# A router exponential moved on ScalarE, and two of eight feature sums moved into the next image's pixel loop

## The chip, the cores and the metric

One core of a Trainium2 chip runs the whole program. The metric is device time in microseconds, the median over several executions. TensorE (PE) multiplies and transposes, VectorE (DVE), ScalarE (ACT) and GpSimd (POOL) do the rest, and SyncE (SP) issues most of the transfers.

## The reference

32 images of 256 channels and 64 x 64 pixels go through a tokenizer, an attention layer and a mixture of six experts, with a layer norm behind each of the last two:

```python
reduce_feats = x.mean((3, 5))                       # 4 x 4 pixels to one token: 256 tokens an image
q = ln(reduce_feats) @ Wq.T                         # one query a token
kv = ln(pixels) @ Wkv.T                             # 16 keys and values a token
h = reduce_feats + softmax(q k) v @ proj.T + proj_b
h = layernorm(h + attention(h))                     # 8 heads over the 256 tokens, with a gate
rh = relu(h @ router_w1 + router_b1)
logits = softmax(rh @ router_w2 + router_b2)        # 6 experts
top_w, top_i = top_k(logits, 2)
weights = softmax(top_w)
h = layernorm(h + sum of the two experts' outputs, weighted)
```

## The kernel before, in words

The first part of the program goes over the images, the second over tiles of rows sorted by expert; the change touches the first part alone. There every engine has its own program, an `image(t, a, r)` that works on three images at once: the tokenizer of image t, the attention of image a = t - 1 and the routing of image r = t - 2. Images 2 to 29 are a hardware loop; 0, 1, 30, 31 and two more calls stand written out. The order in each program is set by hand, and semaphores tie the engines together. An engine does its instructions in the written order, so that one that waits holds all behind it.

An image on TensorE: eight steps of `make_g` (the score weights G, two matmuls each, into the banks of `G_BANKS` in turn), with the attention's first matmuls between them (`turn_h0`, `attn_gate`, `turn_n`, `attn_q`). Step i from 3 on needs the copy of step i - 3 out of its bank. ScalarE makes these copies (`take_gs`), but for steps 5 and 7, which VectorE makes (`G_DVE`, `take_g`). Then comes the loop over 16 pairs of pixel groups (`PAIRS`): `turn_pair` transposes, `score_pair` scores, and `attn_scores` of the eight heads stand at pairs 3, 4, 5, 6, 7, 9, 10 and 12 (`SCORE_SLOTS`). The first `turn_pair` needs the copies of steps 6 and 7. After the loop `attn_out` uses v_scaled, which VectorE makes at pairs 11 and 15 (`scale_v`). The tail pools the pixels, makes the next image's queries (`make_q`, `stack_q`, which needs VectorE's `q_low`), projects to h0, and ends with the router of image a: `turn_h1`, `router`, `logits`.

The router's softmax is in two parts. VectorE ends an image with `softmax_logits(a)`, which subtracts the largest logit (L1146). ScalarE takes the exponential of it (`exp_route(a, 0)`, L857) as the last instruction of the same image. VectorE begins the next image with `norm_h0` (the normed h0 tokens, for `turn_n`) and `compare` (L1151 to L1159), which needs that exponential; then come copy 5, `rank_experts`, copy 7 and `choose`. `exp_route(r, 1)`, the exponential of the second softmax, stands in the pixel loop.

`sum_feats` (L934) sums the 16 pixels of each token, in eight pieces an image, out of two buffers (`feats_pixels`). In image t VectorE makes all eight sums of image t + 2, in its tail, between the softmax of the scores, `q_low`, the attention's last steps and `take_h0`. In image 0 the sums of image 1 stand in the pixel loop too. SyncE loads a piece when the sum two before it is done (`load_feats`). Its order for an image is: four quarters of the pixels (`load_quarter`, each when the scores of the image before have used that quarter), the last six pieces of the next image, the first two pieces of the one after, then six fills of the sorted rows (`fill`). At the start it also stores the expert weights that GpSimd splits (`move_splits`, L312); GpSimd's last five splits stand in image 0 ahead of the root that h0's norm needs (`h0_parts`).

Of the kernel before, what the change touches and what calls it, by code (L numbers as in the profile page):

```python
# [25 lines left out]
def build(nc, x, wq_t, wkv, proj_t, wqkv_t, wgate_t, wfinal_t, vecs, ident_in, masks_in,  # L26
# [21 lines left out]
    E6 = EXPERTS  # L48
# [16 lines left out]
    def at(index, per, n):  # L65

        return index * per + n

    def wait(eng, sem, value):

        if not (isinstance(value, int) and value <= 0):
            eng.wait_ge(sem, value)
# [34 lines left out]
    with ExitStack() as whole:  # L107
# [70 lines left out]
        with ExitStack() as one:  # L178
# [98 lines left out]
            SPLITS = (6, 10, 13)  # L277
            FEATS = QUARTERS * CH
# [7 lines left out]
            def _(sp):  # L286
# [6 lines left out]
                def load_feats(t, ahead, steps):  # L293

                    for k in steps:
                        wait(sp, feats_summed, at(t, FEATS, ahead * FEATS + k - 1))
                        sp.dma_start(XF[:, k % 2, :], x_img[ahead:][t, :, k % CH, k // CH * QP:(k // CH + 1) * QP]).then_inc(feats_loaded[k % 2], 16)
# [6 lines left out]
                def load_raw(i):  # L304
                    if i >= RAW_SLOTS:
                        sp.wait_ge(weight_split, 2 * (i - RAW_SLOTS + 1))
                    w = (ew1, ew2, ew3)[i % 3][i // 3]
                    sp.dma_start(raw_slots[i % RAW_SLOTS], w.rearrange("(c p) n -> p c n", p=P)).then_inc(raw_loaded[i % RAW_SLOTS], 16)

                def store_split(i):  # L310
                    sp.wait_ge(weight_split, 2 * (i + 1))
                    sp.dma_start(split_dram[i // 3, i % 3], split_slots[i % 2].bitcast(F32)).then_inc(split_stored[i % 2], 16)  # L312
# [19 lines left out]
                def move_splits(steps):  # L332
                    for i in steps:
                        store_split(i)
                        if i + RAW_SLOTS < 3 * E6:
                            load_raw(i + RAW_SLOTS)
# [11 lines left out]
                load_quarter(1, 2)  # L348
                load_quarter(1, 3)
                load_feats(0, 2, range(2, FEATS))  # L350
                load_feats(0, 3, range(0, 2))
                move_splits(range(SPLITS[2], 3 * E6))
                sp.wait_ge(spare_stored, 16)
                for h in range(TOK // LOC):
                    sp.dma_start(sorted_dram[E6 * REGION + h * LOC:E6 * REGION + (h + 1) * LOC, :].rearrange(
# [373 lines left out]
            def _(act):  # L729
# [125 lines left out]
                def exp_route(r, n):  # L855
                    wait(act, rt_shifted, at(r, 2, n + 1))
                    act.activation(EL, EL, ACT.Exp).then_inc(rt_exped, 1)  # L857

                def take_gs(t, steps):
                    for i in steps:  # L860
                        if i not in G_DVE:
                            take_g(t, i)

                def take_zs(t, steps):
                    for i in steps:
                        take_z(t, i)

                def image(t, a, r, more=True, after=True):
                    T, B, ROUTE = t is not None, a is not None, r is not None
                    if T: take_gs(t, range(0, 2))  # L870
                    if B: take_h(a)
                    if T: take_gs(t, range(2, 4))
                    if T: take_gs(t, range(4, 6))
                    if B: take_gate(a)
                    if B: take_n(a)
                    if T: take_gs(t, range(6, 8))
                    for p in range(PAIRS):
                        if T: take_xt(t, p)
                        if B:
                            if p == 0: take_attn_q(a)  # L880
                            if p == 1: take_attn_k(a)
                            if p - 1 in SCORE_SLOTS: exp_attn(a, SCORE_SLOTS.index(p - 1))
                        if ROUTE and p == 0: exp_route(r, 1)
                        if T and p == 12: exp_scores(t, 0)
                    if T:
                        if more: take_r(t + 1)
                        take_zs(t, range(0, 2))
                        exp_scores(t, 1)
                        take_zs(t, range(2, 3))
                        if more: take_qn(t + 1)  # L890
                        take_zs(t, range(3, 4))
                        if more: take_q(t + 1)
                        take_zs(t, range(4, 6))
                        if more: take_qs(t + 1, 0)
                        take_zs(t, range(6, 8))
                    if B: take_h1(a)
                    if T:
                        take_agg(t)
                        if more: take_qs(t + 1, 2)
                    if B:  # L900
                        take_router(a)
                        exp_route(a, 0)

                take_r(0)
                take_qn(0)
# [16 lines left out]
            def _(dve):  # L922
# [6 lines left out]
                def sum_feats(t, steps):  # L929

                    for k in steps:
                        wait(dve, feats_loaded[k % 2], at(t - 1, 16 * QUARTERS, 16 * (k // CH + 1)))
                        wait(dve, r_turned, at(t, 1, 0))
                        dve.tensor_reduce(R[:, k % CH, k // CH * LPQ:(k // CH + 1) * LPQ], XF[:, k % 2, :].rearrange(  # L934
                            "p (l n) -> p l n", n=N2), AX.X, ALU.add).then_inc(feats_summed, 1)
# [260 lines left out]
                def image(t, a, r, more=True, after=True):  # L1196
                    T, B, ROUTE = t is not None, a is not None, r is not None
                    if T: tstep.start(t)
                    if B: astep.start(a)
                    if B: norm_h0(a, t)  # L1200
                    if ROUTE: compare(r)
                    if T: take_g(t, G_DVE[0])
                    if ROUTE: rank_experts(r)
                    if T: take_g(t, G_DVE[1])
                    if ROUTE: choose(r)
                    for p in range(PAIRS):
                        if T and p == 10: scale_scores(t, 0)
                        if T and p == 12: softmax_shift(t, 0)
                        if T and p == 13: softmax_divide(t, 0)
                        if B and p - 1 in SCORE_SLOTS: max_attn(a, SCORE_SLOTS.index(p - 1))  # L1210
                        if T:
                            if p in (5, 9, 13): take_scores(t, (p - 5) // 4)
                        if B and p == 15: scale_v(a, 1)
                        if T:
                            pixel_stats(t, p)
                            if p == 14: take_probs(t, 0)
                            if not B and p < FEATS: sum_feats(t + 1, range(p, p + 1))
                        if B:
                            if p == 2: take_v(a)
                            if p == 11: scale_v(a, 0)  # L1220
                        if ROUTE:
                            if p == 1: weigh(r)
                            if p == 3: place(r)
                    if T:
                        take_scores(t, QUARTERS - 1)
                        if more: stats_r(t + 1)
                        scale_scores(t, 1)
                    if B:
                        gate_out(a, 0)
                        gate_out(a, 1)  # L1230
                    if T:
                        if more: norm_q(t + 1)
                        softmax_shift(t, 1)
                        if after: sum_feats(t + 2, range(0, 1))
                        softmax_divide(t, 1)
                        if after: sum_feats(t + 2, range(1, 2))
                        take_probs(t, 1)
                        if after: sum_feats(t + 2, range(2, 4))
                        if more: q_low(t + 1)
                    if B:  # L1240
                        add_attn(a)
                        stats_attn(a)
                    if T:
                        if after: sum_feats(t + 2, range(4, 5))
                        if more: take_qs(t + 1, 1)
                    if B: norm_u(a)
                    if T:
                        if after: sum_feats(t + 2, range(5, FEATS))
                        if more: take_qs(t + 1, 3)
                        take_h0(t)  # L1250
                        stats(H0, LH, amv, tstep, h0_var)
                        tstep.finish()
                    if B:
                        astep.finish()
                        softmax_logits(a)
# [601 lines left out]
```

## Time and profile before

| | us |
|---|---|
| median of 3 runs | 3060.36 (3057.97 to 3061.3) |
| profiled execution, its own time | 3060.05 |
| its span | 3058.0 |
| TensorE busy | 2670.3 (87%) |
| VectorE busy | 2186.7 (72%) |
| ScalarE busy | 1447.9 (47%) |
| GpSimd busy | 1302.5 (43%) |

The span runs from the first to the last instruction of the profiled execution. Each engine's busy time is a share of it; a busy TensorE is not TensorE at its peak, since its matmuls are pipelined. The mean granted clock of TensorE is 0.929 of full speed.

### The profile page before, as it was taken

What the parts mean: (1) busy time and instruction counts of PE and PEld (TensorE: products, weight loads), DVE (VectorE), ACT (ScalarE), POOL (GpSimd) and SP (SyncE); (2) the same over time, 40 slices, a digit from 0 to 9 for tenths busy, and PEclk for the clock granted to TensorE, in tenths of its full rate; (3) what the DMA queues carried; (4) which work ended last, traced back from release to release, by engine and by line L of the source; (5) the groups of instructions that cost most, each with busy time, mean ns of one, the idle gap of its engine ahead of it and who ended that gap; (6) DMA issues with size and microseconds to landing.
All of it is one profiled execution on the core that took longest, in us unless ns stands there. A gap on an engine that the chain in (4) does not pass through costs nothing. (4 is left out here: it accounts for less than half of the span.)

```text
span 3058.0 us, 60954 instructions
## 1 busy us (share of the span) xinstructions
PE 2670.3 (87%) x19420; PEld 2375.2 (78%) x19420; DVE 2186.7 (72%) x5313; ACT 1447.9 (47%) x3197; POOL 1302.5 (43%) x1954
## 2 busy tenths in 40 slices
PE   3689999999999999999999999999999994999970
PEld 2678888888888888888888888888888883877860
DVE  4567777777777777777777777777777554777765
ACT  0345444444444444444445545454445432665654
POOL 2344444444444444444444444444444332566565
PEclk9689999999999999999999999999999887999995
DMA  6554444444444444444444444444443302777858
GB/s 206 192 189 139 142 143 142 141 141 142 141 141 138 141 142 142 140 141 142 141 145 144 144 144 138 138 138 138 138 138 124 127 8 86 262 274 268 268 199 335
DMA packets 158413, 484.78 MB, mean 159 GB/s; under 512 B 24224, under 2 KB 63648, under 8 KB 154016
## 3 DMA queue, kind: packets, MB, share of 16 engines
q1 hardware_dynamic: 129744, 438.11, 43.5%
q0 software_dynamic: 13248, 36.72, 3.1%
q10 hardware_dynamic: 15344, 9.00, 1.0%
q8 instruction: 39, 0.64, 0.1%
q14 instruction: 38, 0.31, 0.0%
HBM read 428.69 MB, written 110.76 MB: 176 GB/s over the span
## 5 line engine op out<-in xcount | busy, mean ns | idle before, releaser
L731 ACT ACTIVATE score_weights_or_pooled<-bank 128x512 f32<-128x512 f32 x448 | 348.2, 826 | 419.2 <-PE bank L539 406.5
L509 PE MATMUL bank<-score_weights_or_pooled,x_image 128*128 128x64 f32 x4096 | 518.0, 271 | 3.1 <-DVE h_turned L1042 3.1
L1037 DVE BATCH_NORM_STATS2 bn_pixels<-x_turned 128x6 f32<-128x256 f32 x1024 | 380.4, 416 | 179.6 <-ACT x_turned L731 169.0
L509 PEld LDWEIGHTS bank<-score_weights_or_pooled,x_image 128*128 128x128 f32 x4096 | 503.5, 194 | 3.3 <-DVE h_turned L1042 3.3
L539 PEld LDWEIGHTS bank<-attn_spread,x_turned 128*128 128x128 f32 x4096 | 488.8, 198 | 16.0 <-issue 9.8
L539 PE MATMUL bank<-attn_spread,x_turned 128*128 128x64 f32 x4096 | 493.3, 280 | 0.3 <-POOL attn_spread L1341 0.3
L731 ACT ACTIVATE x_turned<-bank 128x512 f32<-128x512 f32 x512 | 306.3, 598 | 366.6 <-PE bank L498 362.4
L934 DVE TENSOR_REDUCE feats<-feats_pixels 128x64 f32<-128x1024 f32 x248 | 301.6, 1216 | 223.9 <-DMA feats_pixels<-in_x 223.9
L498 PE MATMUL bank<-ident,x_image 128*128 128x128 f32 x2048 | 315.1, 277 | 1.3 <-DVE score_weights_or_pooled L1031 1.3
L498 PEld LDWEIGHTS bank<-ident,x_image 128*128 128x128 f32 x2048 | 254.0, 147 | 36.9 <-issue 8.4
L1341 POOL TENSOR_TENSOR attn_spread<-attn_scaled,pixel_token_mask 128x512 f32<-128x512 f32 x128 | 165.4, 1311 | 274.1 <-DVE attn_scaled L1075 274.1
L618 PE MATMUL bank<-k,q_masked 128*128 128x256 f32 x1024 | 276.6, 393 | 3.6 <-ACT attn_exp L844 3.5
L844 ACT ACTIVATE attn_exp<-bank,minus_max 128x256 f32<-128x256 f32 x512 | 237.9, 473 | 83.2 <-DVE minus_max L1101 83.2
L1350 POOL TENSOR_TENSOR q_masked<-aggregated,head_mask 128x256 f32<-128x256 f32 x256 | 147.5, 613 | 275.8 <-ACT aggregated L822 275.8
L1308 POOL TENSOR_TENSOR rstd_pixels<-var_pixels,minus_half 128x8 f32<-128x8 f32 x128 | 210.9, 1648 | 10.0
L479 PE MATMUL bank<-q_stacked,wk_stacked 128*128 128x256 f32 x512 | 130.3, 361 | 91.5 <-ACT score_weights_or_pooled L731 91.3
L1736 POOL DMA_INDIRECT expert_sums<-y,row_ids x148 | 143.4, 969 | 156.0 <-DVE row_ids L1672 116.7
L1101 DVE TENSOR_REDUCE minus_max<-bank 128x2 f32<-128x512 f32 x256 | 174.7, 683 | 20.7 <-PE bank L618 17.3
L618 PEld LDWEIGHTS bank<-k,q_masked 128*128 128x128 f32 x1024 | 175.0, 191 | 18.7 <-ACT attn_exp L844 5.5
L1308 POOL TENSOR_TENSOR rstd_attn<-mean_var_attn,minus_half 128x2 f32<-128x2 f32 x32 | 22.3, 696 | 358.9 <-DVE mean_var_attn L105 358.9
L479 PEld LDWEIGHTS bank<-q_stacked,wk_stacked 128*128 128x128 f32 x512 | 88.2, 220 | 111.6 <-ACT score_weights_or_pooled L731 104.3
L1031 DVE COPY score_weights_or_pooled<-bank 128x512 f32<-128x512 f32 x64 | 70.7, 1105 | 102.8 <-PE bank L479 99.4
(265 smaller groups left out, 5471.8 us busy)
## 6 DMA issues: line engine op xcount, KB each, us to landing
x_image<-in_x SPq DMA_DIRECT2D x128, 1024.0 KB, 5.3
feats_pixels<-in_x SPq DMA_DIRECT2D x248, 512.0 KB, 4.3
layer_weights<-expert_weights_split SPq DMA_DIRECT2D x111, 512.0 KB, 6.1
rows_by_expert<-spare_rows SPq DMA_DIRECT2D x206, 264.0 KB, 4.4
rows<-rows_by_expert SPq DMA_DIRECT2D x37, 528.0 KB, 6.9
sums<-expert_sums SPq DMA_DIRECT2D x8, 2048.0 KB, 23.4
expert_weights_split<-q_masked SPq DMA_DIRECT2D x18, 512.0 KB, 3.0
out_dram<-sums ACTq DMA_DIRECT2D x8, 1024.0 KB, 5.6
```

The costliest lines, as they stand in the source:

```text
L479: last = mm(halved(G_BANKS[i % 3])[:, j, :], WKs[:, h, c * P:(c + 1) * P], QS[:, h, :], start=True, stop=True)
L498: last = pe.transpose(halved(p % 2)[:, j, c * P:(c + 1) * P], pixels(c, 2 * p + j), ident[:, :])
L509: last = mm(banks[2 + q % 2][:, (g % GPQ) * SH:(g % GPQ + 1) * SH], pixels(c, g), G[:, c, g * LPG:(g + 1) * LPG, :], start=(c == 0), stop= ...
L539: last = mm(banks[i % 2][:, (g % GPQ) * SH:(g % GPQ + 1) * SH], XT[:, g, c * P:(c + 1) * P], A[:, g, :, :], start=True, stop=True)
L618: last = mm(halved(6 + h % 2)[:, i, :], QM[:, h, i * P:(i + 1) * P], K[:, h // HPC, :], start=True, stop=True)
L731: return act.activation(out, in_, ACT.Copy)
L844: act.activation(EX[:, h, i, :], halved(6 + h % 2)[:, i, :], ACT.Exp, bias=nmax[:, h, i:i + 1], accum_out=esum[:, h, i:i + 1]).then_inc(as ...
L934: dve.tensor_reduce(R[:, k % CH, k // CH * LPQ:(k // CH + 1) * LPQ], XF[:, k % 2, :].rearrange("p (l n) -> p l n", n=N2), AX.X, ALU.add).t ...
L1037: dve.bn_stats(st[:, 2 * p + j, :], XT[:, 2 * p + j, :]).then_inc(stats_done, 1)
L1101: dve.tensor_reduce(nmax[:, h, :], halved(6 + h % 2), AX.X, ALU.max, negate=True).then_inc(as_max, 1)
L1308: pool.tensor_tensor(out, var, halves[:, 0:out.shape[1]], ALU.pow).then_inc(signal, 1)
L1341: pool.tensor_tensor(A[:, g, :, :], PR[:, g, :].unsqueeze(2).to_broadcast([P, GPQ, LPG, HEADS]), pixmask[:, :].rearrange("p (l h) -> p l h ...
```

## The change

The first softmax's exponential goes from the end of ScalarE's image to the next image, behind the copies of steps 0 to 3 (the fourth score weight copy). VectorE's sums 6 and 7 of an image's eight go from the tail of one image to pairs 6 and 7 of the next one's pixel loop; sums 2 to 5 are spread over the places of the tail. At the start SyncE's last weight stores go ahead of two loads that now wait for sums of the next pixel loop.

```diff
                 load_feats(0, 2, range(2, FEATS))
+                move_splits(range(SPLITS[2], 3 * E6))
                 load_feats(0, 3, range(0, 2))
-                move_splits(range(SPLITS[2], 3 * E6))
...
                     if T: take_gs(t, range(2, 4))
+                    if ROUTE: exp_route(r, 0)
                     if T: take_gs(t, range(4, 6))
...
                         take_router(a)
-                        exp_route(a, 0)
...
                             if p == 14: take_probs(t, 0)
-                            if not B and p < FEATS: sum_feats(t + 1, range(p, p + 1))
+                            if not B and p < 6: sum_feats(t + 1, range(p, p + 1))
+                            if more and p in (6, 7): sum_feats(t + 1, range(p, p + 1))
...
                         take_probs(t, 1)
-                        if after: sum_feats(t + 2, range(2, 4))
+                        if after: sum_feats(t + 2, range(2, 3))
                         if more: q_low(t + 1)
                     if B:
                         add_attn(a)
                         stats_attn(a)
                     if T:
-                        if after: sum_feats(t + 2, range(4, 5))
+                        if after: sum_feats(t + 2, range(3, 4))
                         if more: take_qs(t + 1, 1)
                     if B: norm_u(a)
                     if T:
-                        if after: sum_feats(t + 2, range(5, FEATS))
+                        if after: sum_feats(t + 2, range(4, 6))
                         if more: take_qs(t + 1, 3)
```

## Rows read from the trace of the kernel before

**Rows 1.** Timeline of TensorE, end of one image: start, us, line, count [idle <-releaser].

```profile
1451.48 0.61 PE L647 MATMUL bank<-router_w,router_values 128*128 128x6 f32 x4 [0.56 <-ACT router_values L853]
...
1456.53 0.80 PE L479 MATMUL bank<-q_stacked,wk_stacked 128*128 128x256 f32 x2 [2.83 <-ACT score_weights_or_pooled L731]
...
1458.08 3.32 PE L582 MATMUL bank<-h_turned,w_gate 128*128 128x256 f32 x8
...
1464.74 0.63 PE L498 MATMUL bank<-ident,x_image 128*128 128x128 f32 x4
```

**Rows 2.** Timeline of ScalarE, same stretch.

```profile
1454.90 0.21 ACT L857 ACTIVATE route_scratch<-route_scratch 128x12 f32<-128x12 f32 x1 [3.47 <-DVE route_scratch L1146]
```

**Rows 3.** Windows: us, busy PE, PEld, DVE, ACT, POOL, then granted clock, DMA.

```profile
1453.70:1456.50 2.80, 0.00 (x0) 0.00 (x0) 2.11 (x10) 1.33 (x3) 1.89 (x3) 0.58 1.02 367
...
2440.20:2450.20 10.00, 7.95 (x45) 6.63 (x46) 7.50 (x28) 7.55 (x11) 3.35 (x5) 1.00 0.00 1
```

**Rows 4.** Timeline of all engines where image 0 goes over into image 1.

```profile
173.30 0.82 PE L479 MATMUL bank<-q_stacked,wk_stacked 128*128 128x256 f32 x4
...
173.93 2.09 ACT L731 ACTIVATE score_weights_or_pooled<-bank 128x512 f32<-128x512 f32 x2 [1.84 <-PE bank L479]
...
174.88 0.61 POOL L1297 CAST q_masked<-attn_exp 128x512 fp32r<-128x512 f32 x1 [17.83 <-DMA expert_weights_split<-q_masked]
...
176.50 1.99 PE L582 MATMUL bank<-h_turned,w_gate 128*128 128x256 f32 x8
...
183.84 1.12 PE L564 MATMUL bank<-ident,qn_tokens 128*128 128x128 f32 x4 [5.11 <-DVE qn_tokens L1090]
```

**Rows 5.** Timeline of TensorE where image 30 goes over into image 31.

```profile
2440.20 0.61 PE L647 MATMUL bank<-router_w,router_values 128*128 128x6 f32 x4 [0.56 <-ACT router_values L853]
...
2450.17 0.60 PE L498 MATMUL bank<-ident,x_image 128*128 128x128 f32 x4
```

**Rows 6.** Timeline of ScalarE, same stretch as rows 5.

```profile
2441.85 2.04 ACT L731 ACTIVATE score_weights_or_pooled<-bank 128x512 f32<-128x512 f32 x2
...
2444.22 3.01 ACT L731 ACTIVATE score_weights_or_pooled<-bank 128x512 f32<-128x512 f32 x3
```

**Rows 7.** Timeline of VectorE, three steps of compare, same stretch as rows 1.

```profile
1456.51 0.15 DVE L1151 TENSOR_REDUCE route_scratch<-route_scratch 128x2 f32<-128x12 f32 x1
...
1457.39 0.75 DVE L1157 TENSOR_TENSOR route_scratch<-route_scratch 128x72 f32<-128x72 f32 x1
1458.06 0.22 DVE L1158 TENSOR_TENSOR route_scratch<-route_scratch 128x72 f32<-128x72 f32 x1
```

**Rows 8.** Timeline of GpSimd, same stretch as rows 1.

```profile
1456.51 1.53 POOL L1362 TENSOR_TENSOR h_twice_b<-h_twice_b,b_final_row 128x256 f32<-128x256 f32 x2
```

**Rows 9.** Timeline of VectorE, copies 5 and 7, same stretch as rows 5.

```profile
2446.64 1.14 DVE L1031 COPY score_weights_or_pooled<-bank 128x512 f32<-128x512 f32 x1 [1.31 <-PE bank L479]
...
2448.40 1.09 DVE L1031 COPY score_weights_or_pooled<-bank 128x512 f32<-128x512 f32 x1
```

**Rows 10.** Waits in 300 to 2300: us in total, times, longest.

```profile
PE bank L454 <- DVE q_low L1022: 4.4, 18, 0.4
```

**Rows 11.** Timeline of VectorE, sixth and eighth sum in image 0's tail.

```profile
161.04 1.22 DVE L934 TENSOR_REDUCE feats<-feats_pixels 128x64 f32<-128x1024 f32 x1 [0.58 <-DMA feats_pixels<-in_x]
...
166.67 1.22 DVE L934 TENSOR_REDUCE feats<-feats_pixels 128x64 f32<-128x1024 f32 x1 [1.61 <-DMA feats_pixels<-in_x]
```

**Rows 12.** Timeline of VectorE, second and last wait of a pixel loop's second half.

```profile
1482.86 0.69 DVE L1101 TENSOR_REDUCE minus_max<-bank 128x2 f32<-128x512 f32 x1 [0.38 <-PE bank L618]
...
1489.62 0.75 DVE L1037 BATCH_NORM_STATS2 bn_pixels<-x_turned 128x6 f32<-128x256 f32 x2 [0.33 <-ACT x_turned L731]
```

**Rows 13.** Timeline of TensorE, second half of attn_out behind that loop.

```profile
1498.85 1.07 PE L630 MATMUL bank<-attn_exp,v_scaled 128*32 128x256 f32 x16 [0.48 <-DVE v_scaled L1109]
```

**Rows 14.** Timeline of SyncE's queue: first start and length of a run of issues.

```profile
1400.41 21.98 SPq L290 DMA_DIRECT2D x_image<-in_x  x4
1431.31 20.65 SPq L297 DMA_DIRECT2D feats_pixels<-in_x  x8
```

## The prediction, made before the changed kernel had run

> **What bounds the kernel now.** I read the page first (TensorE busy 87% of the span, no other engine above 72%), then the timelines of one image on every engine, the granted clock over the same stretch, the waits, SyncE's queue, and last the two ends of the image loop, where the same code runs under other conditions. Inside an image TensorE runs almost without a gap. What it loses, it loses where one image ends and the next begins. Count time there from L, the start of the router's logits matmuls: L is 1451.48, and the first pixel transpose of the next image starts at 1464.74, 13.26 us later [rows 1]. In between lies one idle time of 2.83 us, before the fourth step of make_g, released by a ScalarE copy. That copy was late because ScalarE sat 3.47 us before the router's exponential, which stands ahead of all score weight copies and waits for VectorE's L1146 [rows 2]; VectorE is late because of the feats sums in its tail. The idle has a second price: the granted clock of that stretch is 0.58 [rows 3], and the eight gate matmuls behind it take 3.32 us, at the 1.2 GHz level; the same eight at 2.4 GHz take 1.99 us [rows 4].
>
> There is a picture of this boundary without late sums: image 30 sums nothing, so the boundary into image 31 has VectorE early and the old place of the exponential. There L is 2440.20 and the first transpose starts at 2450.17: 9.97 us, with a granted clock of 1.00 throughout [rows 3, 5].
>
> **The exponential.** Nothing is added or removed: one 0.21 us instruction moves. The first copy no longer waits for VectorE. make_g's first pair starts as the logits end, 0.5 us after L (they take 0.61 and overlap) [rows 5], and a copy that waits for nothing else starts 0.63 us after such a pair, as 173.30 and 173.93 show [rows 4]; so the first copy starts at L+1.1. From the first copy to the start of the third is 2.37 us (the h0 copy lies between), and two more take 2 x 1.00 [rows 6]; the exponential starts at L+5.5 and VectorE can go on at L+5.7. Against image 31, where the first copy started at L+1.65 [rows 6], ScalarE's later copies gain 0.55 us less 0.12 for the exponential's own slot (it overlaps its neighbour).
>
> The move has a cost: compare now waits for it on VectorE, and behind compare stand the two copies that VectorE makes itself (steps 5 and 7), and the first pixel transpose waits for step 7. Compare takes 1.98 us from L1151's start to L1159's end in the boundary of before, but L1157 takes 0.75 us and L1158, of the same shape, 0.22 [rows 7]; L1157 runs beside a GpSimd add, and L1158 starts as that ends [rows 8]. GpSimd's adds are over by L+4.6 when VectorE's tail is early, so compare should miss them. Bounds: 1.30 us (L1157 as L1158, L1153 shorter by the same kind of wait) and 1.98. Then copy 5 and the ranking, 1.76, and copy 7, 1.09 [rows 9], with 0.1 for the last semaphore: the transpose starts at L+9.95 to L+10.6. TensorE itself is free at 9.97 - 0.43 = L+9.5, so VectorE ends last. I take L+10.2, nearer to the short compare, since the long one shows its cause beside it: a gain of 3.06 us a boundary, bounds 2.66 and 3.31. The Trainium skill has a rule for this ("SBUF — State Buffer", section "SBUF: two separate sides"): a VectorE operation with two SBUF inputs and a GpSimd operation exclude one another for a whole instruction. By it compare takes the short time and the transpose would start at L+9.95, some 7 us less over the run; by the long row it would start at L+10.6, some 12 us more. The trace agrees [rows 7, 8], but no run here shows compare in its new place.
>
> Does the exponential get its input in time? Its input was ready at L+3.4 even with the late tail [rows 2], so the forecast holds though the tail should stay as late as now. The exponential of the second softmax, the prefix matmuls and the scatter come behind compare with microseconds to spare.
>
> **The sums in the tail.** Six instead of eight, and SyncE's loads with them: a load waits for the sum two before it, so the last sums stood waiting for transfers. Now q_low comes after the third sum and not the fourth, and the h1 rows one sum earlier. TensorE waits for q_low 4.4 us in 27 images [rows 10], 0.16 each; I take 0.15, bounds 0 and 0.3. The rest of the shorter tail only makes h0 and its norm early, and these are no longer what ends last.
>
> **The two sums in the pixel loop.** Each is 1.22 us [rows 11], and a following instruction starts some 0.08 us before its predecessor's end (L1157 to L1158) [rows 7]: 2.28 us are added at pairs 6 and 7. From there to the end of the loop VectorE has four waits of 0.33 to 0.38 us [rows 12]; with the lost overlap of 0.08 they absorb 4 x 0.43 = 1.7 us. So VectorE ends the loop 0.6 us later. On the way nothing is starved: pair 8 has no scores, so the exponentials that come later are still over 1 us ahead of the scores that need them. But at the end TensorE already waits 0.48 us for v_scaled before the second half of attn_out [rows 13], so the 0.6 lands there in full. Bounds: 0 and 2.28 (nothing absorbed). The sums read one SBUF operand and run at 1.22 us everywhere they stand now, beside GpSimd too.
>
> **SyncE's queue.** The last two feats loads of an image wait for those two sums, and the six fills and the next image's quarters queue behind them: the fills go from the boundary to the second half of the loop, and the first two quarters are held back some 9 us. The quarters are needed only at the next boundary, and the last one is issued where it is now, so I cost this at nothing; its cover is the time between the last quarter (1422.4) and the first feats load of the tail (1431.31) [rows 14].
>
> **The first boundary.** move_splits no longer waits for sums 6 and 7 of image 0: its first store may go when the sixth sum ends, at 162.26, not the eighth, at 167.89, 5.6 us earlier [rows 11]. GpSimd waits 17.83 us for that store, and its root for h0 stands behind the splits; TensorE then idles 5.11 us for the normed tokens [rows 4]. I take 5.5 us, bounds 3 and 8 (q_low is early there too).
>
> **The sum.** Per boundary 3.06 + 0.15 - 0.60 = 2.61 us. There are 29 such (images 1 to 29 into the next; into 31 there is nothing to gain, and image 30 has slack for its sums): 75.7. With 5.5 at the start: 81 us. The profiled execution took 3060.05 us (span 3058.0 and 2.05 around it), the median of the runs is 0.3 above: 2979 us.
>
> **The rivals.**
> A. The forecast, 2979, own range 2953 to 3005: chance 0.70.
> B. VectorE becomes the loop's bound. It has little idle left there, and if each sum delays an exponential that TensorE waits for, the 2.28 is paid in full: 3.06 + 0.15 - 2.28 = 0.93, 27 + 5.5 us, 3027. Against it: the four waits, and slots 8 and 11, which hold no scores. 0.10.
> C. The clock still falls. TensorE keeps four or five gaps of 0.3 to 0.7 us at the boundary instead of one of 2.83; at 1.2 GHz gate and attn_q take 1.3 us more each (3.32 against 1.99, [rows 1, 4]); half of it lies beside VectorE's chain, and the transpose starts at L+11.7: 13.26 - 11.7 + 0.15 - 0.6 = 1.1 us a boundary, 3022. Against it: the boundary into image 31 has such gaps too and keeps the clock [rows 3]. 0.10.
> D. Slower: the third feats sum of the tail waits for its transfer. Fills and four quarters are now issued in one run. Ended one behind another (the fills over by 1417, then 4 x 5.3 us of landing) they are done at 1438 instead of 1428, and a load issued at 1431.3 lands 6 to 7 us late. q_low has 2.7 us to spare; the rest, about 4, stalls stack_q: 2.6 - 4 = -1.4 a boundary, 3095 with the start's gain. It decides from 5.3 us of delay on. Against it: a quarter's transfer occupies the engines for some 2.7 us of its 5.3, and the fills landed in one run too. 0.06.
> E. Within 0.2% (6 us, about what a measurement of this kernel can tell from no change): the idle before make_g's fourth step only moves to the first transpose, which starts near L+12.8; the gain left equals the loop's 0.6, and the start alone remains: 3055. From L+12.8 on the move of the exponential is worth nothing; that takes a fourth copy 2.6 us later than worked out. 0.04.
>
> **How the numbers follow.** Faster: A, B and C, 0.90. Same: E, 0.04. Slower: D, 0.06. D and E lie outside the range with a part of A's fast end; the range takes in B and C: 2953 to 3030.
>
> **What the profile after would show.** Right: ScalarE without the 3.5 us before L857, which stands behind the fourth copy; no idle over 1 us on TensorE between logits and first transpose, this stretch about 10.2 us with VectorE's copy 7 as the last releaser; the eight gate matmuls in 2 us and a granted clock of 1.00; two sums in the loop and 1.1 us before the second half of attn_out instead of 0.48; the fills beside the loop; the first boundary's 5.11 us gone or below 1. Wrong: idle on TensorE in the score slots (B), a clock of 0.5 in the boundary (C), a sum of the tail waiting several us for DMA and stack_q behind it (D).

## The result, and the profile after

The changed kernel took 2971.98 us (median of 4 runs, 2948.65 to 2979.42) against 3060.83 of the kernel before beside it: a ratio of 0.970, 95% interval 0.964 to 0.975. The forecast was 2979, range 2953 to 3030. The profiled execution took 2979.42 us (span 2977.4, 80.6 less than before) and is the slowest of the four runs; the terms of the sum did not all come out as forecast. Positions below count from L again, the start of the router's logits matmuls; the third column is the median over the images of the hardware loop, worked out from TensorE's timelines.

| term, us | forecast | measured |
|---|---|---|
| boundary, L to first pixel transpose | 13.26 to 10.2, gain 3.06 | 13.22 to 9.90, gain 3.32 |
| loop, first to second half of attn_out | 0.60 lost | 1.56 to 2.41, 0.85 lost |
| tail, second half of attn_out to the aggregate matmuls | gain 0.15 | 21.51 to 21.11, gain 0.40 |
| one image in all | gain 2.61 | 75.06 to 72.23 (means), gain 2.83 |
| start, first L | gain 5.5 | 250.67 to 255.61, 4.94 lost |

At the first L the changed kernel was 4.94 us behind. The 28 images from there to the end of the hardware loop gained 79.3, image 30 another 4.1, and the rest of the program, from the boundary into image 31 on, another 2.2: the 80.6 of the spans. The forecast had 5.5 at the start and 75.7 behind it; measured were a loss of 4.9 and a gain of 85.6. That the whole came out on the forecast is luck: an error of some 10 us at the start and one of some 10 us the other way behind it cancelled.

TensorE at one boundary of the changed kernel, from its timeline:

```profile
1411.35 0.61 PE L647 MATMUL bank<-router_w,router_values 128*128 128x6 f32 x4 [0.56 <-ACT router_values L853]
...
1413.71 0.50 PE L479 MATMUL bank<-q_stacked,wk_stacked 128*128 128x256 f32 x2 [0.39 <-ACT score_weights_or_pooled L731]
1414.66 0.50 PE L479 MATMUL bank<-q_stacked,wk_stacked 128*128 128x256 f32 x2 [0.45 <-ACT score_weights_or_pooled L731]
1415.09 2.00 PE L582 MATMUL bank<-h_turned,w_gate 128*128 128x256 f32 x8
...
1419.14 1.99 PE L582 MATMUL bank<-normed_turned,w_qkv 128*128 128x256 f32 x8 [0.64 <-ACT normed_turned L731]
1421.22 0.63 PE L498 MATMUL bank<-ident,x_image 128*128 128x128 f32 x4
```

ScalarE and VectorE in the same stretch, from their timelines:

```profile
1412.53 2.08 ACT L731 ACTIVATE score_weights_or_pooled<-bank 128x512 f32<-128x512 f32 x2 [1.24 <-PE bank L479]
...
1416.72 0.23 ACT L857 ACTIVATE route_scratch<-route_scratch 128x12 f32<-128x12 f32 x1
```

```profile
1412.68 0.17 DVE L1146 TENSOR_TENSOR route_scratch<-route_scratch 128x12 f32<-128x12 f32 x1
...
1417.00 0.17 DVE L1151 TENSOR_REDUCE route_scratch<-route_scratch 128x2 f32<-128x12 f32 x1 [2.42 <-ACT route_scratch L857]
...
1417.68 0.22 DVE L1157 TENSOR_TENSOR route_scratch<-route_scratch 128x72 f32<-128x72 f32 x1
1417.82 0.23 DVE L1158 TENSOR_TENSOR route_scratch<-route_scratch 128x72 f32<-128x72 f32 x1
...
1418.19 1.08 DVE L1031 COPY score_weights_or_pooled<-bank 128x512 f32<-128x512 f32 x1
...
1419.99 1.08 DVE L1031 COPY score_weights_or_pooled<-bank 128x512 f32<-128x512 f32 x1
```

The 2.83 us of [rows 1] is 0.39, the 3.47 us before L857 [rows 2] is gone, and the gate matmuls take 2.00 us instead of 3.32. The first copy starts at L+1.18 (forecast L+1.1), the exponential at L+5.37 (L+5.5), long after its input (L1146 at 1412.68, L+1.33), and L1157 takes 0.22 us instead of 0.75 [rows 7].

The loop: the two sums on VectorE's timeline, and the second half of attn_out on TensorE's, to be held against [rows 12, 13].

```profile
1437.20 1.20 DVE L934 TENSOR_REDUCE feats<-feats_pixels 128x64 f32<-128x1024 f32 x1
...
1439.58 1.20 DVE L934 TENSOR_REDUCE feats<-feats_pixels 128x64 f32<-128x1024 f32 x1
...
1446.99 0.75 DVE L1037 BATCH_NORM_STATS2 bn_pixels<-x_turned 128x6 f32<-128x256 f32 x2 [0.32 <-ACT x_turned L731]
```

```profile
1456.20 1.07 PE L630 MATMUL bank<-attn_exp,v_scaled 128*32 128x256 f32 x16 [1.34 <-DVE v_scaled L1109]
```

SyncE's queue from its timeline, for [rows 14]: fills (L302) and quarters (L290) now go out in the second half of the loop.

```profile
1441.53 3.94 SPq L302 DMA_DIRECT2D rows_by_expert<-spare_rows  x6
1445.77 8.19 SPq L290 DMA_DIRECT2D x_image<-in_x  x4
```

The start, on GpSimd's and TensorE's timelines, against [rows 4]; the last row is attn_out in image 1:

```profile
171.23 0.61 POOL L1298 CAST q_masked<-attn_exp 128x512 fp32r<-128x512 f32 x1 [12.54 <-DMA expert_weights_split<-q_masked]
```

```profile
180.04 1.12 PE L564 MATMUL bank<-ident,qn_tokens 128*128 128x128 f32 x4 [7.21 <-DVE qn_tokens L1090]
...
220.07 1.07 PE L630 MATMUL bank<-attn_exp,v_scaled 128*32 128x256 f32 x16 [2.06 <-DVE v_scaled L1109]
```

Windows of the same profile: us, busy TensorE (matmuls), granted clock, DMA share, GB/s.

```profile
1411.00:1422.00 11.00, 9.09 (x50) 1.00 0.00 0
...
200.00:220.00 20.00, 18.01 (x156) 1.00 0.64 215
220.00:240.00 20.00, 19.93 (x100) 0.57 0.83 314
```

The boundary has its full clock, where 0.58 stood before [rows 3]. The normed tokens of image 0 come 3.8 us earlier (180.04 against 183.84), but behind the 2.06 us before attn_out's second half the clock goes to half from about 221.8 to 238.7 us, and that loses more than the start had gained. How much of the 3.8 us is the change's own, this pair of profiles does not show: in the kernel before, TensorE's clock was at half from 157 to 171 us, in image 0, and in the profile here from 143 to 153.

### The profile page after: what moved, and what is told of

It reads as the page before. It is cut to its first block and busy times, and to the rows that moved or that the text cites. A ratio compares the mean times of both kernels' runs of the same rounds, so it can differ in the third digit from the quotient of the medians.

```text
span 2977.4 us, 60954 instructions
## 1 busy us (share of the span) xinstructions
PE 2617.3 (88%) x19420; PEld 2333.3 (78%) x19420; DVE 2155.5 (72%) x5313; ACT 1430.0 (48%) x3197; POOL 1301.2 (44%) x1954
## 5 line engine op out<-in xcount | busy, mean ns | idle before, releaser
L539 PEld LDWEIGHTS bank<-attn_spread,x_turned 128*128 128x128 f32 x4096 | 495.1, 200 | 16.2 <-POOL attn_spread L1342 9.5
L539 PE MATMUL bank<-attn_spread,x_turned 128*128 128x64 f32 x4096 | 499.3, 282 | 0.7 <-POOL attn_spread L1342 0.7
L479 PE MATMUL bank<-q_stacked,wk_stacked 128*128 128x256 f32 x512 | 121.8, 331 | 28.3 <-ACT score_weights_or_pooled L731 28.0
L1380 POOL DMA_INDIRECT rows_by_expert<-h_rows,row_index x128 | 127.0, 992 | 40.2 <-issue 40.2
L582 PE MATMUL bank<-normed_turned,w_qkv 128*128 128x256 f32 x512 | 125.2, 388 | 19.8 <-ACT normed_turned L731 19.8
```

The lines of the kernel that those rows point to most:

```text
L539: last = mm(banks[i % 2][:, (g % GPQ) * SH:(g % GPQ + 1) * SH], XT[:, g, c * P:(c + 1) * P], A[:, g, :, :], start=True, stop=True)
```

## The experiments

**The exponential alone.** The kernel before with one line moved; all eight sums stay in the tail.

```diff
                     if T: take_gs(t, range(2, 4))
+                    if ROUTE: exp_route(r, 0)
...
                         take_router(a)
-                        exp_route(a, 0)
```

> The kernel before with the exponential alone moved behind the fourth score weight copy; all eight sums stay in the tail. Theory 1 (either part alone removes the boundary's idle; the sums in the pixel loop then only cost): boundary from the logits matmuls to the first pixel transpose 9.9 to 10.2 us although VectorE's tail stays 2 us late, 0.48 us before the second half of attn_out as before, no stretch of half clock in image 1; period near 71.8 us, about 2957 us. Rival (both parts are needed: VectorE's late tail makes the normed tokens and compare late): boundary 11.5 us or more, period above 73 us, 3010 to 3030 us.

2962.62 us, ratio 0.967 (0.965 to 0.970); the changed kernel beside it on the same chip had 0.972 (0.971 to 0.974). TensorE's timeline:

```profile
1045.20 0.61 PE L647 MATMUL bank<-router_w,router_values 128*128 128x6 f32 x4 [0.56 <-ACT router_values L853]
...
1055.25 0.63 PE L498 MATMUL bank<-ident,x_image 128*128 128x128 f32 x4 [0.18 <-DVE score_weights_or_pooled L1031]
```

The boundary is 10.05 us here, 10.16 in the median, the period 72.04, the idle before attn_out's second half 0.5. The rival is refuted: the exponential gets its input in time although VectorE's tail stays late, as the forecast had argued. One moved line gives the whole gain.

**The sums alone.** The changed kernel with the exponential back at its old place.

```diff
-                    if ROUTE: exp_route(r, 0)
...
                         take_router(a)
+                        exp_route(a, 0)
```

> The changed kernel with the exponential put back at the end of ScalarE's image; the two sums stay in the pixel loop. Theory 1: VectorE is early, the exponential no longer waits, the boundary is that into image 31 of the kernel before (9.97 us), 1.3 us before the second half of attn_out; period 72.3 us, 2975 to 2990 us. Rival (both parts are needed: ScalarE still waits over 1 us for the shifted logits): first copy after L+2.3, boundary 11 us or more, above 3010 us.

3017.45 us, ratio 0.985 (0.983 to 0.987): where the rival had it (above 3010). ScalarE's and TensorE's timelines at one boundary (L is 1355.54, the first transpose comes at 1365.94), and a window (columns as above) over another:

```profile
1357.08 0.21 ACT L857 ACTIVATE route_scratch<-route_scratch 128x12 f32<-128x12 f32 x1 [1.59 <-DVE route_scratch L1146]
```

```profile
1358.71 0.50 PE L479 MATMUL bank<-q_stacked,wk_stacked 128*128 128x256 f32 x2 [1.18 <-ACT score_weights_or_pooled L731]
```

```profile
1280.00:1300.00 20.00, 17.96 (x94) 0.83 0.00 0
```

ScalarE still waits 1.59 us, so theory 1 fell here: VectorE with six sums in its tail is not as early as in image 30, which has none. The first copy comes at L+2.0, earlier than the rival had it. TensorE idles 1.18 us; where the clock holds, as at this boundary, that makes 10.40 us, and in 23 of 28 images it falls and the boundary takes 10.9 to 12.2 (11.5 in the median of all). Period 73.68 in the mean.

**The two sums at pairs 0 and 1.** There VectorE waits 1.1 to 1.7 us for each pair's copy in the changed kernel; image 0 is left as it was.

```diff
-                            if more and p in (6, 7): sum_feats(t + 1, range(p, p + 1))
+                            if not B and p in (6, 7): sum_feats(t + 1, range(p, p + 1))
+                            if B and more and p in (0, 1): sum_feats(t + 1, range(6 + (0, 1).index(p), 7 + (0, 1).index(p)))
```

> The changed kernel with the two sums at pairs 0 and 1 of the pixel loop (images 1 to 30) instead of 6 and 7, where VectorE has waits of 1.1 to 1.7 us for ScalarE's transposed pixels. Theory 1 (the 0.86 us that the sums add before the second half of attn_out comes from VectorE having no slack between pairs 6 and 15): that idle is back at 0.5 us, image 1 keeps its clock, period 71.4 us, about 2945 us. Rival (the sums delay weigh, place or the first row maxima, and the cost only moves to another wait): period 72 us or more, 2965 to 2985 us.

2946.08 us, ratio 0.960 (0.958 to 0.963). TensorE's timeline:

```profile
1306.33 1.07 PE L630 MATMUL bank<-attn_exp,v_scaled 128*32 128x256 f32 x16 [0.47 <-DVE v_scaled L1109]
```

The idle is that of [rows 13] again, the boundary 9.88, the tail 21.11, the period 71.36: 0.86 less than the changed kernel, and no other stretch of the image grew. So the sums cost their place, not their length. What did not come as expected is the clock: in this profile it was at half for some 17 us in image 2, behind an idle time of 1.87 us.

**The changed kernel again**, twice, without an edit.

> The changed kernel once more, for a second profile and more times. Theory 1 (the spread of its times is the clock that falls or does not fall in a stretch of image 1, behind a TensorE gap of about 2 us): a profile without half clock near 230 us is some 9 us shorter than one with it, every period is 72.2 us in both. Rival (the spread lies in the hardware loop or in the expert stage): the periods or the stretch behind the last logits differ between the two profiles by more than 5 us in sum.

> The changed kernel a third time, beside the combination on the same chip. Theory 1 (the start, image 1 and image 30 alone vary): period 72.2 us in the hardware loop once more, and a half-clock stretch behind the v_scaled idle of image 1, as in both profiles before; 2960 to 2985 us. Rival (the hardware loop varies too): a period off by over 0.2 us.

2976.99 and 2984.31 us (ratios 0.972 and 0.975, 0.971 to 0.974 and 0.973 to 0.977). The first of the two profiles agreed with theory 1: half clock in image 1, period 72.2 throughout, its span 18 us shorter than that of the profile above, in part since image 30 kept its clock. The other refuted it: in image 1 the clock held behind the same 2.06 us, and it fell twice in the hardware loop. Its timeline of TensorE, and a window over the fall:

```profile
1093.61 1.07 PE L630 MATMUL bank<-attn_exp,v_scaled 128*32 128x256 f32 x16 [1.35 <-DVE v_scaled L1109]
```

```profile
1080.00:1095.00 15.00, 13.65 (x131) 1.00 0.98 362
1095.00:1113.00 18.00, 18.00 (x81) 0.53 0.38 125
```

That image took 8.2 us longer than its neighbours. In the three profiles every stretch of half clock from the attn_out of image 1 to that of image 31 begins within 3 us of the end of the idle before attn_out's second half: 1.34 to 2.06 us in images 1 to 29, about 2.75 in image 30 and 1.78 in image 31 (2.76 in image 30 of the kernel before too, with half clock behind it). Not every such idle brings one; the spread of 2949 to 2993 us fits a different number of falls in each run, though only profiled runs show them.

**The last weight stores two loads earlier**, on top of pairs 0 and 1.

```diff
-                load_feats(0, 2, range(2, FEATS))
+                load_feats(0, 2, range(2, 6))
                 move_splits(range(SPLITS[2], 3 * E6))
+                load_feats(0, 2, range(6, FEATS))
```

> The kernel with the sums at pairs 0 and 1, and SyncE's last weight stores of image 0 moved ahead of two more feats loads (6 and 7, whose sums now stand in the next loop). Theory 1 (GpSimd's root for h0 stands behind splits that wait for those stores): the first store goes near 159 us instead of 163.5, GpSimd's wait falls from 12.5 to about 8 us, TensorE's idle before the normed tokens from about 7 to about 3 us, the first logits come 4 us earlier; hidden in the spread of the whole time (2935 to 2960 us). Rival (the wait is for the transfer's landing on a crowded queue, not for its issue): the idle stays at 5 us or more.

2945.26 us, ratio 0.962 (0.959 to 0.965): not to be told from the kernel with the pairs alone. Timelines of GpSimd and TensorE:

```profile
172.44 0.61 POOL L1300 CAST q_masked<-attn_exp 128x512 fp32r<-128x512 f32 x1 [6.12 <-DMA expert_weights_split<-q_masked]
```

```profile
181.91 0.66 PE L565 MATMUL bank<-ident,qn_tokens 128*128 128x128 f32 x4 [0.69 <-DVE qn_tokens L1091]
```

Idle times alone mislead here, since the clock of image 0 moves all of them. The kernel with the pairs alone had it at half until 160 us, this one until 162, so these two can be compared: the first store goes at 166.7 us for 168.5, GpSimd's wait is 6.12 for 13.81 and the normed tokens come at 181.91 for 185.62, though TensorE is 2.7 us later at the transposes of the h tokens before them; its idle is 0.69 for 7.11. The mechanism holds. The store did not go near 159 us; in the last experiment, where the clock was back by 138 us, it went at 157.1.

**The exponential behind the second copy**, otherwise the changed kernel.

```diff
                     if T: take_gs(t, range(0, 2))
+                    if ROUTE: exp_route(r, 0)
                     if B: take_h(a)
                     if T: take_gs(t, range(2, 4))
-                    if ROUTE: exp_route(r, 0)
```

> The changed kernel with the exponential two copies earlier, behind the second. Theory 1 (in the changed kernel VectorE's copy 7 ends last, some 0.25 us behind TensorE's own order): compare now runs beside GpSimd's adds, L1157 takes 0.75 us again instead of 0.22, but it is done long before copy 5; the boundary falls from 9.9 to about 9.65 us, set by ScalarE's normed copy and attn_q; 7 us less over the run, less than the spread shows. Rival (TensorE's order ends last already in the changed kernel): the boundary stays at 9.9 us or grows by the 0.1 us of the exponential's slot.

2969.27 us, ratio 0.970 (0.969 to 0.972). Timelines of VectorE, GpSimd and TensorE at one boundary:

```profile
1335.55 0.17 DVE L1151 TENSOR_REDUCE route_scratch<-route_scratch 128x2 f32<-128x12 f32 x1
...
1336.24 0.72 DVE L1157 TENSOR_TENSOR route_scratch<-route_scratch 128x72 f32<-128x72 f32 x1
1336.88 0.22 DVE L1158 TENSOR_TENSOR route_scratch<-route_scratch 128x72 f32<-128x72 f32 x1
```

```profile
1335.34 1.53 POOL L1363 TENSOR_TENSOR h_twice_b<-h_twice_b,b_final_row 128x256 f32<-128x256 f32 x2
```

```profile
1332.18 0.61 PE L647 MATMUL bank<-router_w,router_values 128*128 128x6 f32 x4 [0.56 <-ACT router_values L853]
...
1341.88 0.60 PE L498 MATMUL bank<-ident,x_image 128*128 128x128 f32 x4
```

The boundary is 9.70 here and 9.64 in the median, the period 71.95: 0.26 less at the boundary, as worked out. L1157 is back at 0.72, starts beside GpSimd's adds and ends as they do (1336.87). The whole time cannot tell this kernel from the changed one, as expected. So VectorE's copy 7 was last in the changed kernel, by that quarter of a microsecond.

**The exponential behind the normed tokens' copy**, the opposite direction.

```diff
-                    if ROUTE: exp_route(r, 0)
                     if T: take_gs(t, range(4, 6))
                     if B: take_gate(a)
                     if B: take_n(a)
+                    if ROUTE: exp_route(r, 0)
```

> The changed kernel with the exponential three copies later, behind the normed tokens' copy. Theory 1 (compare, copy 5, the ranking and copy 7 are a chain on VectorE that starts with the exponential): the exponential starts at L+7.5 instead of L+5.4, the first transpose 2.1 us later, boundary near 12 us, 60 us more over the run if the clock holds, about 3035 us, more if it falls. Rival (VectorE has slack there): boundary below 10.5 us, 2970 to 2985 us.

3060.33 us, ratio 1.000 (0.998 to 1.001): the whole gain is gone. TensorE's timeline, and windows over two boundaries one behind the other:

```profile
1011.17 0.63 PE L498 MATMUL bank<-ident,x_image 128*128 128x128 f32 x4 [2.21 <-DVE score_weights_or_pooled L1031]
```

```profile
1380.00:1400.00 20.00, 15.74 (x82) 0.91 0.00 0
...
1460.00:1480.00 20.00, 17.16 (x109) 1.00 0.00 0
```

The boundary is 11.98 us as theory 1 said, 2.1 more, released by copy 7. The rest is the clock: behind the 2.2 us of idle it falls in 13 of 28 images, mostly in every second one, and the periods are 74.3 without a fall and 76.0 with one. One image took 82.5, with a fall behind attn_out's idle.

**All three together**: pairs 0 and 1, the second copy, the stores.

> The three edits that helped, together: sums at pairs 0 and 1, the exponential behind the second score weight copy, the last weight stores ahead of two more feats loads. Theory 1 (the gains lie at different places and add): boundary 9.65 us, 0.5 us before the second half of attn_out, period 71.1 us, about 2938 us. Rival (VectorE, now with the sums at the loop's start, delays the ranking's later steps or the first pixel statistics, or the clock falls more often): period 71.4 us or more, 2945 us or more.

2930.49 us (2923.16 to 2947.81), ratio 0.958 (0.955 to 0.961), beside 0.975 of the changed kernel. Timelines of SyncE and TensorE:

```profile
157.14 0.43 SPq L312 DMA_DIRECT2D expert_weights_split<-q_masked  x1
```

```profile
173.10 0.66 PE L565 MATMUL bank<-ident,qn_tokens 128*128 128x128 f32 x4 [1.99 <-DVE qn_tokens L1091]
...
1002.45 1.07 PE L631 MATMUL bank<-attn_exp,v_scaled 128*32 128x256 f32 x16 [0.47 <-DVE v_scaled L1110]
```

Boundary 9.65, tail 21.11, period 71.09: the gains add, and the version beats both kernels. Against pairs 0 and 1 alone (0.960 and, with the stores, 0.962) the whole time shows no clear difference; the stretches do. The 1.99 us of idle before the normed tokens stand beside 6.93 in the second profile of the changed kernel, whose clock was back at much the same time. The clock fell here too, in image 2, for 17 us.

## Why the prediction was right, and where it was not

**The exponential: right, at the edge of its bounds.** Each position on the way came within 0.15 us, and the boundary, 9.87 at the one shown, lies just under the lower bound of L+9.95. What decided it was compare: 1.26 us from L1151 to L1159's end (bounds 1.30 and 1.98). The rule of the Trainium skill ("SBUF — State Buffer", section "SBUF: two separate sides"), that a VectorE operation with two SBUF inputs and a GpSimd operation that reads SBUF exclude each other, agrees in both directions: L1157 takes 0.22 us with the adds over (they end at 1416.04) and 0.72 where compare was moved back beside them. Taking 10.2 cost 0.26 us an image. Rival E, for which the fourth copy had to come 2.6 us later, is out by these positions; moving the exponential 2.1 us later did show how little is needed.

**The tail: undersized.** Forecast was 0.15 for q_low, with bounds of 0 and 0.3; measured was 0.40, and with the exponential alone the tail stays at 21.56. Of the 0.40, 0.38 lie ahead of stack_q. A wait for q_low costs more than its idle time, 0.19 in the mean: stack_q otherwise starts some 0.19 before the matmuls ahead of it end (1471.91 against 1472.10 here), and that overlap is lost as well. The forecast counted such an overlap in the loop, but not here. TensorE's timeline in the changed kernel:

```profile
1468.42 3.68 PE L539 MATMUL bank<-attn_spread,x_turned 128*128 128x64 f32 x32
1471.91 0.36 PE L454 MATMUL bank<-q_high,stack_rows 128*128 128x256 f32 x1
```

The early h1 rows gained nothing more: TensorE now has an idle of 0.24 before the aggregate matmuls, released by a ScalarE copy.

**The loop: undersized by 0.25.** The place was right, the second half of attn_out, and so was the way there. The sums add 2.24 (a following row starts 1.12 behind each); 1.39 was absorbed, not 1.7, since one of the four waits counted on is still there (0.32, at 1446.99). TensorE is not starved on the way: the stretches from the first transpose to attn_out are the same in both kernels (32.56 us in the median), so B is out.

**The start: the sign was wrong.** GpSimd's root does stand behind the splits, and in all three profiles of the changed kernel SyncE issues the first store as soon as the sixth sum has ended. But the step "5.11 us gone or below 1" fails in all three: the idle before the normed tokens is 7.21, 6.93 and 7.11 us. It took the store's gain off an idle of one profile and held the rest of image 0 still. The rest does not stand still: the clock of image 0 falls at other times in each profile. The store goes at 163.5, 161.9 and 168.5 us (168.3 in the kernel before), and TensorE reaches the transposes of the h tokens, before that idle, at 168.55, 166.24 and 174.21 (174.44). What the change is worth there shows best between two profiles whose clock was at half until 160 us, the exponential alone, with the old order of the stores, and the third profile of the changed kernel. SyncE's and TensorE's timelines, first of the one, then of the other:

```profile
171.51 0.89 SPq L312 DMA_DIRECT2D expert_weights_split<-q_masked  x1
...
186.68 1.11 PE L564 MATMUL bank<-ident,qn_tokens 128*128 128x128 f32 x4 [8.53 <-DVE qn_tokens L1090]
```

```profile
168.49 0.43 SPq L312 DMA_DIRECT2D expert_weights_split<-q_masked  x1
...
185.58 1.11 PE L564 MATMUL bank<-ident,qn_tokens 128*128 128x128 f32 x4 [7.11 <-DVE qn_tokens L1090]
```

The store goes 3.0 us earlier, and of that 1.1 us reach TensorE: GpSimd goes on 8.3 us behind the store's issue in the changed kernel and 6.4 in the other, and why, no run here shows. The second step that failed is the loop's term, which was counted for images whose idle stays near 1 us: in image 1 it went from 1.36 to 2.06, and in two of the three profiles the clock fell behind it. The three have their first L 1.8 to 4.9 us behind the kernel before.

**C and D.** In the loop of the three profiles the clock held at every boundary, with idle times of 0.39 to 0.64 us; what C feared came at another place, attn_out. The third sum of the tail waits 1.99 us for its transfer, 2.01 before, and TensorE waits for no q_low behind it: quarters and fills are issued by 1454, before the tail's loads begin at 1463.7. D is out.

**What the two parts are worth.** Alone the exponential brings 3.0 us an image, the sums 1.4, both 2.8. Next to the exponential the sums' move gives 0.26 at the boundary and 0.45 in the tail and takes 0.85 in the loop. The forecast's own terms have it as a loss too (0.15 - 0.60), but it did not draw that out, and did not ask what the sums would do without the exponential.

What stays open: why the clock falls behind some of these idle times and not behind others of the same length, and how the length of the whole in unprofiled runs divides among such falls.

## What to carry to other kernels

When two edits attack the same wait, work out each alone as well: here one moved line did everything, and the other paid its way only once it was put where its engine waits anyway. Work that is moved into a loop should go where the engine has waits of its length in front of the next hand-over, not merely where no consumer stands beside it. An idle time on TensorE of 1 to 3 us should be costed twice, as itself and as a chance that the clock falls behind it.

## What was unexpected of the hardware

At half clock TensorE can stay for long while it is busy throughout: 18.00 of 18.00 us at a granted clock of 0.53, begun behind an idle time of 1.35 us. It costs 8.2 us where it happens in an image of 72.2. Behind the boundary's idle times of 0.39 to 0.64 us the three profiles of the changed kernel show none in the loop (with the exponential alone there was one of 3.4 us, with the stores earlier there were three). Behind 2.6 to 2.9 us, in the kernel before, it fell at each of the 28 boundaries; behind 1.18 us (the boundary, with the sums alone moved) in 23 of 28 images, behind 2.2 us (the late exponential) in 13 of 28, and behind 1.34 us at attn_out in 2 of some 80 images of the loop in the three profiles of the changed kernel. So here the length of an idle time alone does not tell whether the clock falls.
